# A causal attention stage on one core: scores in three PSUM banks of 512 columns instead of two tiles of 1024, and a second bank for the projection

## The edit

The scores get three PSUM tensors of 512 columns in place of two of 1024. A chunk, the unit in which ScalarE takes absolute values and signs, is now at most 512 columns wide; a head has 40 chunks in place of 24. ScalarE handles the first two chunks of a tile where it handled the first one, and the third and fourth where it handled the second. A chunk's scores wait until the sign of the chunk that used the same bank before has been taken. The projection gets two banks, used in turns, so that a unit waits for VectorE's reading of the unit before the last.

```diff
--- before.py
+++ after.py
@@ -58,7 +58,7 @@
 def chunks(i):
 
     w = P * (i + 1)
-    return [(0, w)] if w <= 1024 else [(0, 1024), (1024, w - 1024)]
+    return [(c, min(512, w - c)) for c in range(0, w, 512)]
 
 
 def banks(i):
@@ -83,9 +83,24 @@
 
 NCH = chunk_no(NT)
 NBK = bank_no(NT)
-LONG = [i for i in TILES if len(chunks(i)) == 2]
+LONG = [i for i in TILES if len(chunks(i)) > 2]
 NLONG = 2 * len(LONG)
 NPB = 3 * NB
+
+
+def score_bank(parity, j):
+
+
+    return (j + parity) % 3
+
+
+def chunks_before(h, parity, j):
+
+
+    if j >= 3:
+        return NCH * h + j - 2
+    before = [c for c in range(NCH) if score_bank(1 - parity, c) == score_bank(parity, j)][-1]
+    return NCH * (h - 1) + before + 1
 
 
 def embed_phase(nc, d, x_hi, x_lo, early):
@@ -316,9 +331,9 @@
         z_half = sb("z_half", [P, 2, 512], F16)
         we_in = [sb(f"we_in{i}", [P, PIECE]) for i in range(2)]
         we = [sb(f"we{i}", [P, 2, PIECE], F16) for i in range(2)]
-        p_score = [ps(f"p_score{i}", [P, 1024]) for i in range(2)]
+        p_score = [ps(f"p_score{i}", [P, 512]) for i in range(3)]
         p_turn = [ps(f"p_turn{i}", [P, 512]) for i in range(2)]
-        p_proj = ps("p_proj", [P, 512])
+        p_proj = [ps(f"p_proj{i}", [P, 512]) for i in range(2)]
         p_z = ps("p_z", [P, 512])
 
         consts_set = sem("b_consts_set")
@@ -493,17 +508,17 @@
                 if 0 in quarters:
                     if k == 0:
                         wait(pe, w_lo_done, h)
-                    wait(pe, proj_read, NPB * h + k)
+                    wait(pe, proj_read, NPB * h + k - 1)
                 for r in quarters:
                     if what < 2:
                         for n, (wx, xx) in enumerate(((w_hi, x_hi), (w_lo, x_hi), (w_hi, x_lo))):
-                            last = pe.matmul(p_proj[:, :], wx[:, what, r, :], xx[:, r, b * 512:(b + 1) * 512],
+                            last = pe.matmul(p_proj[k % 2][:, :], wx[:, what, r, :], xx[:, r, b * 512:(b + 1) * 512],
                                              start=(r == 0 and n == 0), stop=(r == DC - 1 and n == 2))
                         continue
                     cols = slice(b * 512 + r * P, b * 512 + (r + 1) * P)
                     for c in range(DC):
                         for n, (wx, xx) in enumerate(((w_hi, x_hi), (w_lo, x_hi), (w_hi, x_lo))):
-                            last = pe.matmul(p_proj[:, r * P:(r + 1) * P], xx[:, c, cols], wx[:, what, c, :],
+                            last = pe.matmul(p_proj[k % 2][:, r * P:(r + 1) * P], xx[:, c, cols], wx[:, what, c, :],
                                              start=(c == 0 and n == 0), stop=(c == DC - 1 and n == 2))
                 if 3 in quarters:
                     last.then_inc(proj_done, 1)
@@ -513,21 +528,16 @@
                 i = TILES[p]
                 if i % 4 == 0 and quarter == 0:
                     pe.wait_ge(proj_split, NPB * h + 3 * (i // 4) + 2)
-                c0 = 512 * quarter
-                m = min(512, P * (i + 1) - c0)
-                if m <= 0:
+                if quarter >= len(chunks(i)):
                     return
-                n = quarter // 2
-                no = NCH * h + chunk_no(p) + n
-                s = (chunk_no(p) + n) % 2
-                if quarter % 2 == 0:
-                    wait(pe, sign_done, no - 1)
-                o = c0 % 1024
+                c0, m = chunks(i)[quarter]
+                j = chunk_no(p) + quarter
+                s = score_bank(parity, j)
+                wait(pe, sign_done, chunks_before(h, parity, j))
                 for x, (qx, kx) in enumerate(((q_hi, k_hi), (q_hi, k_lo), (q_lo, k_hi))):
-                    last = pe.matmul(p_score[s][:, o:o + m], qx[parity][:, i * P:(i + 1) * P],
+                    last = pe.matmul(p_score[s][:, 0:m], qx[parity][:, i * P:(i + 1) * P],
                                      kx[parity][:, c0:c0 + m], start=(x == 0), stop=(x == 2))
-                if o + m == chunks(i)[n][1]:
-                    last.then_inc(scores_done, 1)
+                last.then_inc(scores_done, 1)
 
             def turn(h, p, n):
 
@@ -618,16 +628,16 @@
                 wait(v, proj_split, no - 1)
                 if what == 2:
                     v.scalar_tensor_tensor(
-                        by_cos[k % 2][:, :].rearrange("p (t e) -> p t e", t=4), p_proj[:, :].rearrange("p (t e) -> p t e", t=4),
+                        by_cos[k % 2][:, :].rearrange("p (t e) -> p t e", t=4), p_proj[k % 2][:, :].rearrange("p (t e) -> p t e", t=4),
                         1.0 / WS, bv[parity][:, :].rearrange("p (a e) -> p a e", a=1).to_broadcast([P, 4, P]), ALU.mult,
                         ALU.add).then_inc(proj_read, 1)
                     return
                 cols = slice(b * 512, (b + 1) * 512)
-                v.scalar_tensor_tensor(by_cos[k % 2][:, :], p_proj[:, :], bqk_at(0, P, what, h), cos[:, cols], ALU.add,
+                v.scalar_tensor_tensor(by_cos[k % 2][:, :], p_proj[k % 2][:, :], bqk_at(0, P, what, h), cos[:, cols], ALU.add,
                                        ALU.mult).then_inc(cos_done, 1)
-                v.scalar_tensor_tensor(by_sin[k % 2][0:64, :], p_proj[64:P, :], bqk_at(64, P, what, h), sin[0:64, cols],
+                v.scalar_tensor_tensor(by_sin[k % 2][0:64, :], p_proj[k % 2][64:P, :], bqk_at(64, P, what, h), sin[0:64, cols],
                                        ALU.add, ALU.mult).then_inc(cos_done, 1)
-                v.scalar_tensor_tensor(by_sin[k % 2][64:P, :], p_proj[0:64, :], bqk_at(0, 64, what, h), sin[64:P, cols],
+                v.scalar_tensor_tensor(by_sin[k % 2][64:P, :], p_proj[k % 2][0:64, :], bqk_at(0, 64, what, h), sin[64:P, cols],
                                        ALU.add, ALU.mult).then_inc(proj_read, 1)
 
             def bqk_at(p0, p1, what, h):
@@ -638,9 +648,9 @@
             def maximum_first(h, p):
 
                 i = TILES[p]
-                if len(chunks(i)) == 1:
+                if i not in LONG:
                     return
-                v.wait_ge(abs_done, NCH * h + chunk_no(p) + 1)
+                v.wait_ge(abs_done, NCH * h + chunk_no(p) + 2)
                 v.tensor_reduce(parts[:, i % 4, 0:1], a[i % 4][:, 0:1024], AX.X, ALU.max).then_inc(part_done, 1)
 
             def maximum(h, p):
@@ -650,7 +660,7 @@
                 tri = a[i % 4][:, P * i:P * (i + 1)]
                 v.tensor_tensor(tri, tri, mask[:, :], ALU.mult).then_inc(masked, 1)
                 v.wait_ge(masked, NT * h + p + 1)
-                if len(chunks(i)) == 2:
+                if i in LONG:
                     v.tensor_reduce(parts[:, i % 4, 1:2], a[i % 4][:, 1024:P * (i + 1)], AX.X, ALU.max).then_inc(part_done, 1)
                     v.wait_ge(part_done, NLONG * h + 2 * LONG.index(i) + 2)
                     v.tensor_reduce(bias[:, i % 4:i % 4 + 1], parts[:, i % 4, :], AX.X, ALU.max,
@@ -745,18 +755,19 @@
                     act.activation((q_hi, k_hi)[what][parity][:, b * 512:(b + 1) * 512], by_cos[k % 2][:, :],
                                    ACT.Copy).then_inc(proj_hi_done, 1)
 
-            def abs_and_sign(h, p, n):
+            def abs_and_sign(h, parity, p, which):
                 i = TILES[p]
-                if n >= len(chunks(i)):
-                    return
-                c0, w = chunks(i)[n]
-                no = NCH * h + chunk_no(p) + n
-                s = (chunk_no(p) + n) % 2
-                if n == 0:
-                    wait(act, total_done, NT * h + p - 3)
-                act.wait_ge(scores_done, no + 1)
-                act.activation(a[i % 4][:, c0:c0 + w], p_score[s][:, 0:w], ACT.Abs, scale=SCORE).then_inc(abs_done, 1)
-                act.activation(sign[i % 4][:, c0:c0 + w], p_score[s][:, 0:w], ACT.Sign).then_inc(sign_done, 1)
+                for n in which:
+                    if n >= len(chunks(i)):
+                        return
+                    c0, w = chunks(i)[n]
+                    j = chunk_no(p) + n
+                    s = score_bank(parity, j)
+                    if n == 0:
+                        wait(act, total_done, NT * h + p - 3)
+                    act.wait_ge(scores_done, NCH * h + j + 1)
+                    act.activation(a[i % 4][:, c0:c0 + w], p_score[s][:, 0:w], ACT.Abs, scale=SCORE).then_inc(abs_done, 1)
+                    act.activation(sign[i % 4][:, c0:c0 + w], p_score[s][:, 0:w], ACT.Sign).then_inc(sign_done, 1)
 
             def exponentials(h, p):
                 i = TILES[p]
@@ -810,7 +821,7 @@
                 if behind:
                     high_halves(behind[0], behind[2], (0, 1))
                 if i < NT:
-                    abs_and_sign(h, i, 0)
+                    abs_and_sign(h, parity, i, (0, 1))
                 if got := lagged(h, i, 1, prev):
                     exponentials(got[0], got[2])
                 if got := filler_at(h, i, 1, prev):
@@ -818,7 +829,7 @@
                 if behind:
                     high_halves(behind[0], behind[2], (2, 3))
```

(2 more changed lines are left out.)

## What the kernel has to compute

```python
q = einsum('bpd,hde->bphe', x, W_Q) + b_Q          # same for k, v; rotary on q and k
scores = where(causal, einsum('bqhd,bkhd->bhqk', q, k) / sqrt(128), 0)
max_v  = max(abs(scores), axis=-1, keepdims=True)
attn_w = sign(scores) * exp(sign(scores) * scores - max_v)
attn   = attn_w / (sum(abs(attn_w), axis=-1, keepdims=True) + 1e-6)
out    = einsum('bqhd,hdm->bqm', einsum('bkhd,bhqk->bqhd', v, attn), W_O) + b_O
```

## Where the time went without the edit

| | |
|---|---|
| median of 3 executions | 3217.49 us (3211.44 to 3218.7) |
| the profiled execution | 3222.11 us, span 3220.3 us |
| TensorE matmul busy over the span | 2611.4 us (81%) |
| VectorE busy | 2212.6 us (69%) |
| ScalarE busy | 1827.8 us (57%) |
| GpSimd busy | 1884.3 us (59%) |
| 0 to 270 us | embedding and, at its end, the start of attention |
| 270 to 2300 us | attention, and at its end the output projection and routing |
| 2300 to 3220 us | for the most part experts: TensorE busy 806.21 of 920 us |

### Profiler output for the unedited kernel

One profiled execution on the slowest core, in us unless ns is written; L12 is line 12 of the kernel. 1 busy time (PEld: TensorE's weight loads), 2 busy tenths in 40 slices (PEclk: granted clock), 3 DMA queues, 4 the chain that ended last, 5 costly groups with the idle time before them and its releaser, 6 DMA issues. The chain is left out here.

```text
span 3220.3 us, 62037 instructions
## 1 busy us (share of the span) xinstructions
PE 2611.4 (81%) x19360; PEld 1583.6 (49%) x19360; DVE 2212.6 (69%) x4318; ACT 1827.8 (57%) x3235; POOL 1884.3 (59%) x1944
## 2 busy tenths in 40 slices
PE   7688787887888778887788778865998899899993
PEld 2344444444444444444444444433444666677772
DVE  6387877877778778788788787866577444445552
ACT  1276676776767667677677676765000444444441
POOL 5376666766666667667676676653110566566662
PEclk9789998999999999999899999987998899999997
DMA  5132121121121211112112122122531788888887
GB/s 173 40 91 65 37 67 59 48 66 41 59 66 41 71 51 56 60 40 69 60 48 67 41 66 63 40 80 62 219 113 41 206 210 180 195 193 200 184 185 219
DMA packets 188115, 311.85 MB, mean 97 GB/s; under 512 B 18560, under 2 KB 119808, under 8 KB 181312
## 3 DMA queue, kind: packets, MB, share of 16 engines
q1 hardware_dynamic: 149344, 214.31, 20.7%
q0 software_dynamic: 37632, 91.25, 14.2%
q10 hardware_dynamic: 864, 3.03, 0.3%
HBM read 357.28 MB, written 122.70 MB: 149 GB/s over the span
## 5 line engine op out<-in xcount | busy, mean ns | idle before, releaser
L871 POOL TENSOR_TENSOR a<-a,sign 128x512 f32<-128x512 f32 (+3 forms) x640 | 641.9, 1028 | 561.5 <-ACT a L764 549.1
L691 DVE SCALAR_TENSOR_TENSOR wt_lo<-p_turn,wt_hi 128x512 f16<-128x512 f32 (+3 forms) x640 | 370.6, 607 | 378.5 <-ACT wt_hi L775 374.6
L775 ACT ACTIVATE wt_hi<-p_turn 128x512 f16<-128x512 f32 (+3 forms) x640 | 328.7, 543 | 476.2 <-PE p_turn L543 474.1
L543 PE MATMUL p_turn<-ident_a,a 128*128 128x128 f32 x2176 | 364.0, 287 | 89.5 <-DVE wt_lo L691 56.1
L543 PEld LDWEIGHTS p_turn<-ident_a,a 128*128 128x128 f32 x2176 | 268.3, 147 | 228.0 <-issue 105.4
L1442 PE MATMUL p_up<-xd_hi,wd 128*128 128x128 f16 x3840 | 347.4, 222 | 40.2 <-issue 17.1
L1412 POOL DMA_INDIRECT scratch_sum<-y,tok_at x160 | 253.9, 1587 | 200.4 <-ACT y L1481 116.7
L500 PE MATMUL p_proj<-x_hi,w_hi 128*128 128x512 f16 x512 | 221.5, 433 | 155.5 <-DVE by_sin L630 108.1
L1442 PE MATMUL p_up<-xd_lo,wd 128*128 128x128 f16 x1920 | 337.9, 222 | 0.0
L1442 PEld LDWEIGHTS p_up<-xd_hi,wd 128*128 128x128 f16 x3840 | 305.6, 99 | 47.5 <-issue 31.4
L665 DVE TENSOR_REDUCE total<-a 128x1 f32<-128x128 f32 (+15 forms) x256 | 326.6, 1276 | 0.3 <-POOL a L871 0.3
(11 more groups left out here) (184 smaller groups left out, 6383.1 us busy)
## 6 DMA issues: line engine op xcount, KB each, us to landing
wd<-scratch_wsplit SPq DMA_DIRECT2D x160, 1280.0 KB
we_in<-in_wexp SPq DMA_DIRECT2D x256, 160.0 KB, 2.4
scratch_wsplit<-we SPq DMA_DIRECT2D x256, 160.0 KB, 2.2
scratch_z<-z_half SPq DMA_DIRECT2D x64, 256.0 KB, 2.0
zs<-scratch_z SPq DMA_DIRECT2D x16, 1024.0 KB, 10.9
w_in<-in_wqkv SPq DMA_DIRECT2D x16, 768.0 KB, 4.2
sum<-scratch_sum SPq DMA_DIRECT2D x8, 1024.0 KB, 8.1
scratch_sum<-in_zero SPq DMA_DIRECT2D x18, 256.0 KB, 4.9
```

The costliest lines, as they stand in the source:

```text
L543: last = pe.transpose(p_turn[s][:, j * P:(j + 1) * P], a[i % 4][:, (b + j) * P:(b + j + 1) * P], ident[:, :])
L691: v.scalar_tensor_tensor(wt_lo[:, b:b + m, cols], p_turn[(bank_no(p) + n) % 2][:, 0:m * P].rearrange("p (j n) -> p j n", j=m), PS, wt_hi[: ...
L775: act.activation(wt_hi[:, b:b + m, i % 4 * P:(i % 4 + 1) * P], p_turn[(bank_no(p) + n) % 2][:, 0:m * P].rearrange("p (j n) -> p j n", j=m) ...
L871: pool.tensor_tensor(a[i % 4][:, cols], a[i % 4][:, cols], sign[i % 4][:, cols], ALU.mult).then_inc(signed_done, 1)
```

## Forecast, written ahead of the run

No engine was taken as full; a loop of waits among TensorE, ScalarE and VectorE sets the attention step. Sum: 3217 - 95 (projection waits) + 22 (ScalarE's pieces) - 10 (first head) = 3134 us, range 3050 to 3215.

## Measured

Run time stayed within half a per cent, up by 0.41%.

The changed kernel takes 3222.59 us in the median of 14 executions, the kernel before 3211.16 us in 14 beside it: ratio 1.0041, 95% interval 1.0024 to 1.0058. It is slower by 0.4%. Its profiled execution took 3227.59 us (span 3225.8 us). The executions of one kernel spread over 20 to 27 us, and the profiled one of the kernel before (3222.11 us) lies 11 us above its median and that of the score part alone 13 us, up to 1 us per head, so times are compared by the ratios and stages by the traces.

The account below looks back on a forecast made before the run.

Parts of the forecast that it names:

- half of the 190 us: Attention stage: of TensorE's projection waits, 190 us over 16 heads, half counted as gained, 95 us off 3217.
- other waits: Attention stage: waits estimated to take up half of the 190 us, since VectorE is at 79% and paces many steps.
- VectorE's idle time in front of wt_lo: Attention stage: 137.6 us of 1500 us idle, part of which should close because transposes come earlier; no size given.
- the first head's serial projections: First head: its projection units run one behind the other; the second bank was to give back 10 us.
- 87 us of extra ScalarE time: Attention stage: 16 more pairs of ScalarE instructions per head, 169 ns per cut, 5.4 us per head, 87 us in all.
- a quarter, 22 us: Attention stage: share of ScalarE's added 87 us expected to show on the path, +22 us.
- A slip that didn't matter: Attention stage: a head was taken to have nine pieces of 1024 columns and to last 122 us.
- The rival named for "slower": Attention stage: ScalarE paces, 87 us land whole, fourth chunk's wait replaces the projection's; about 3264 us; slower had chance 0.14.

Follow-up runs that it names:

- the score part alone: Kernel before with three score banks of 512 columns but only one projection bank; 3222.42 us, ratio 1.0031 to the kernel before.

## Review

### Why the prediction was wrong

The prediction was 3134 us, faster with a chance of 0.8; measured were 3222.59 us against 3211.16, 0.41% slower. The main cause: in the loop over the heads the second projection bank gains nothing and costs about 34 us. It lets TensorE run ahead into a stall of about 3.5 us directly in front of the products with the values, which then start at half the clock, while ScalarE waits for the transposes behind them. With the old wait put back in the loop, both banks in place, the kernel took 0.9935 of the time before, and without it 1.0041: the difference is 34 us, by the two intervals 25 to 43. The gain of 31.5 us at the start and about 10 us for ScalarE's smaller pieces complete the sum: -31.5 + 34 + 10 = +12.5 us, against 13 measured (0.41% of 3211). The sum holds to some 10 us only, for a second bank in the first head alone took off 39 to 44 us, and why it is more than the 31.5 us that the trace shows at the start stays open.

- **The step that failed: "half of the 190 us" of projection waits was taken as gained in the loop.** The prediction counted TensorE's waits for its one projection bank (145.7 us in 1500 us, 190 over all heads), put half down to "other waits", since VectorE's own work paces many steps, and half, 95 us, as gain. The reason was right, but it held for all of the 190 us. The waits vanished (145.7 us in 1500 us to none) and came back in full further down TensorE's fixed order: its waits for wt_lo rose from 31.1 to 147.1 us, for the row of inverses from 59.9 to 91.0, for signs from 7.1 to 39.1. VectorE's idle time in front of wt_lo, part of which was to close, grew from 137.6 to 161.9 us. VectorE and ScalarE didn't get their work done any earlier where the traces were laid side by side: from the reading of the projection to a tile's maximum VectorE took 7.13 us with one projection bank and with two, and the row of inverses was copied 5.9 us after the start of the tenth tile's exponential with either. Even with the loss of clock (next point) taken away by 14 products that nothing reads, running ahead gained nothing that can be told from the noise: the kernel then took 0.9923 of the time before, against 0.9935 with the old wait.
- **What wasn't foreseen: the clock.** The place is the step from the exponential of a head's tenth tile to that of the eleventh. With one bank TensorE stalled 1.99 us ahead of the projection, the granted clock averaged 0.53 over 3.6 us a little later, and projection and score products that nobody waited for took the loss. With two banks it stalled 3.49 us directly ahead of the products with the values; the granted clock was 0.50 (1.2 GHz) in the 3.0 us behind the stall, 7.4 of these products per head took about 0.6 us instead of 0.38, and the first twelve took 4.04 us instead of 2.59, while ScalarE waited for the transposes behind them. The Trainium skill, "TensorE: Matmul & The Clock Gate", section "HAM oscillation — how this bites in real kernels", describes bursts that start at the lower clock after each wait for data; this trace agrees (0.50 after 3.49 us idle), with a wait for ScalarE in the place of one for a DMA. With 14 products that nothing reads in that stall the clock stayed at 1.00, and the time fell from 1.0041 to 0.9923 of the time before, with the waits for wt_lo no smaller (156.0 us). That run also shows that the clock is the cause and not a late row of inverses: the row came no earlier in it. The step accounts for about 1.5 us per head (16.0 to 14.5); the remaining microsecond or so per head, some 0.4 of it in one other step, has not been traced.
- **The start was under-sized.** 10 us were put down for the first head's serial projections; it was 31.5. Besides the waits for VectorE, which end, the clock stays up there (products of 512 columns 417 ns on average in place of 494). The Trainium skill, "Perfetto Trace Analysis", section "Matmuls", advises that independent matmul groups rotate through PSUM banks so that ScalarE's or VectorE's reading of one overlaps the next. At the start the trace agrees (71.3 to 39.8 us); in the loop the projection's waits for the bank go as well, but no time is gained. A second bank for the first head alone, with the loop as before, took 3170.87 us, ratio 0.9862.
- **ScalarE's pieces: mechanism right, unit cost too high.** 87 us of extra ScalarE time were taken from durations (169 ns for each cut of a piece of 1024 columns in two) and a quarter, 22 us, put on the path. By start times a cut costs about 0.05 us, or 1.6 us per head for 32 cuts. Cutting ScalarE's pieces alone cost 0.45% (0.26 to 0.64), the score part as a whole 0.31% (0.16 to 0.45): 10 to 14 us. The banks' own tighter waits cost nothing that can be seen beside it.
- **A slip that didn't matter:** a head has ten pieces of 1024 columns, not nine; a head takes 130.7 us, not 122.
- **The rival named for "slower"** (ScalarE becomes the pacer, fourth chunks wait for signs) isn't what happened either: waits for signs did grow, to 39.1 us, but they grew as much, to 41.5, in the run with the 14 products in the stall, which is faster than the kernel before.

### What to carry to other kernels

Before counting a wait as gain, go down the same engine's order to the next instruction that waits for the same paced engine: if that one would have waited as long anyway, the wait only moves, and the gain is nil. Then ask what stands right behind the new place of the stall: here a stall of TensorE in front of work that others wait for cost the low clock behind it as well (4.04 us in place of 2.59 for twelve products), while one in front of work with slack was free, so an early wait can be worth keeping. And a buffer that pays in a serial prologue can be had for the prologue alone: here that took 1.4% off (ratio 0.9862).

### What the runs showed of the hardware

- More work made the kernel faster: 14 products that nothing reads, 3.19 us of TensorE per head, kept the granted clock at 1.00 and took off 1.2% (1.0041 to 0.9923).
- ScalarE's durations overlap: one of 512 columns from PSUM lasts 0.59 to 0.62 us, but the next one starts 0.47 to 0.48 us after it. The cost of cutting an instruction is read from the starts (0.05 us per cut of 1024 columns in two), not from the durations (0.169 us). The Trainium skill, "Perfetto Trace Analysis", section "Optimizing Scalar/DVE Operations", gives about 51 ns per instruction for ScalarE on PSUM and says that the profiled latency is about twice as much since part of it overlaps with the next instruction; the starts agree.
